# A two-layer graph attention and expert kernel: fewer dense tiles, two-pair visits in layer 2, whole-row edge gathers

## The edit

In layer 1 the dense tiles go from 13 to 10: 4 blocks instead of 5, 100 dense steps instead of 125, and 58 pairs instead of 46 (290 gathers for 230). In layer 2 they go from 14 to 13: still 7 blocks and 175 steps, but one tile in the last block, and 46 pairs instead of 42 (230 gathers for 210). A visit of layer 2 writes a 32-row tile of its bank instead of a 128-row tile with zero columns, and two pairs are visited in turn; a slot is given back when the visits of both are done. Block 0's scores have a buffer of their own, so block 1's are loaded before the table's stores. The edge keys of each group come by one indirect DMA instead of 12 and 20.

```diff
-NE, ND = 13, 14
+NE, ND = 10, 13
-GROUP_R = tuple(n * P // RUN for n in GROUP_V)
+GROUP_P = tuple(-(-n // WIN) * WIN for n in GROUP_N)
...
-PAIR1 = [28 + p * 86 // PAIRS for p in range(PAIRS)]
+PAIR1 = [26 + p * 71 // PAIRS for p in range(PAIRS)]
 PAIR2 = [3 + p * 164 // PAIRS2 for p in range(PAIRS2)]
...
+        vb0 = sb("vb0", [P, B1[0][1], HEADS, P])
+        erow = [orow[:, 3, :], orow[:, 4, :]] + [vb0[:, 0, k:k + 2, :].rearrange("p h n -> p (h n)") for k in (0, 2)]
...
-        W2 = [ring_a[:, W2_AT + k * W_PAIR:W2_AT + (k + 1) * W_PAIR].rearrange("p (e c) -> p e c", c=P) for k in range(P // PW)]
+        W2 = [ring_a[:, W2_AT + k * PAIR * PW:W2_AT + (k + 1) * PAIR * PW].rearrange("p (e c) -> p e c", c=PW) for k in range(P // PW)]
...
+        def visited(n, m):
+            if n < PAIRS:
+                return n * PAIR + m + 1
+            return (PAIRS + (n - PAIRS) // 2 * 2) * PAIR + 2 * (m + 1)
...
             def block_rows(b):
                 t0, k = B1[b]
-                sp.wait_ge(s_r, b * NT)
+                if b > 1:
+                    sp.wait_ge(s_r, b * NT)
...
             half_tile_rows(1)
+            block_rows(1)
             for t in range(NT):
                 sp.wait_ge(s_scl, t + 1)
...
             for g in range(2):
-                for k in range(GROUP_R[g]):
-                    pool.indirect_dma_start(Gk[g][0:GROUP_N[g], k * RUN:(k + 1) * RUN], None, runs,
-                                            bass.IndirectOffsetOnAxis(rows_i[0:GROUP_N[g], g, k:k + 1], 0)).then_inc(s_rg[g], 16)
+                pool.indirect_dma_start(Gk[g][0:GROUP_P[g], 0:GROUP_V[g] * P], None, runs,
+                                        bass.IndirectOffsetOnAxis(rows_i[0:GROUP_P[g], g:g + 1], 0)).then_inc(s_rg[g], 16)
...
                 for k in range(PAIR):
-                    after(pool, s_pv, before * PAIR + k + 1 if before >= 0 else 0)
+                    after(pool, s_pv, visited(before, k) if before >= 0 else 0)
...
-            pool.memset(ring_a[:, W2_AT:W2_AT + P // PW * W_PAIR], 0.0).then_inc(s_wz, 1)
...
-            def edge_pair2(p):
+            def edge_pairs2(p):
                 t, k = ND + p // (P // PW), p % (P // PW)
-                if k == 0 and t - 2 >= ND:
+                if p % (P // PW) == 0 and t - 2 >= ND:
                     pe.wait_ge(s_xb, NE + E2[t - 2] + 1)
-                pe.wait_ge(s_pw, PAIRS + p + 1)
-                pair2(PAIRS + p, lambda m: W2[k][:, m, :], bank[4 + t % 2], k == 0, p == last_pair2(t))
+                pe.wait_ge(s_pw, PAIRS + p + 2)
+                for m in range(PAIR):
+                    for o in (p, p + 1):
+                        k = o % (P // PW)
+                        ins = pe.matmul(bank[4 + t % 2][k * PW:(k + 1) * PW, 0:W2T], W2[k][:, m, :], slot_of(PAIRS + o)[0][:, m, 0:W2T],
+                                        start=(m == 0), stop=(m == PAIR - 1))
+                    ins.then_inc(s_pv, 2)
...
                     for p in PAIR2_AT.get(q2, ()):
-                        edge_pair2(p)
+                        if p % 2:
+                            edge_pairs2(p - 1)
```

More of the change, by code:

```diff
@@ L86 @@
 assert max(GROUP_N) <= P and DW * VISITS <= 512 and PAIR * P <= (PAD_ROWS - ROWS) * P
-assert LOOP_ROWS <= NE and (NW - EW) % 2 == 0 and B1[-1][0] + B1[-1][1] == NE
+assert PAIRS2 % 2 == 0 and LOOP_ROWS <= NE and (NW - EW) % 2 == 0 and B1[-1][0] + B1[-1][1] == NE
 assert MAX_TILES + NT + 1 <= SLOT_TILES and MAX_TILES < SLOT_COLS
@@ L194, in edge_row @@
 def edge_row(t):
[L195 to L200, removed]
+    return (t - NE) % 4
+for _t in range(NE, NT - 4):
+    _g, _h = (next(g for g in G1 if t in g.tiles) for t in (_t, _t + 4))
+    assert _g.turn[_g.tiles.index(_t)] - 1 < _h.norm[_h.tiles.index(_t + 4)]
+assert min(g.norm[0] for g in G1 if not g.dense) > NT
 for _b in range(len(B1) - 1):
@@ L338, in build @@
         iota_r = [iota_k] + [sb(f"iota_r{k}", [P, NT * (hi - lo)], f16) for k, (lo, hi) in enumerate(REACH) if k]
-        wbase = sb("wbase", [P, WCOLS])
         part_i = sb("part_i", [P, 1], i32)
@@ L356, in build @@
         r0_f = sb("r0_f", [P, 2])
-        rows_i = sb("rows_i", [P, 2, max(GROUP_R)], i32)
+        rows_i = sb("rows_i", [P, 2], i32)
         bad = sb("bad", [P, 4])
@@ L425, in build @@
         gd_f, glo_f, ghi_f, gkk_f = (spare[:, k * GCOLS:(k + 1) * GCOLS] for k in range(4))
+        wbase = spare[:, 4 * GCOLS:4 * GCOLS + WCOLS]
         a12 = spare[:, 0:4 * D].rearrange("p (l s c) -> p l s c", l=2, s=2)
@@ L695, in _ @@
             for q in range(END1):
-                if q % NT == 0 and 0 < q // NT < len(B1):
+                if q % NT == 0 and 1 < q // NT < len(B1):
                     block_rows(q // NT)
@@ L977, in _ @@
                 act.wait_ge(s_vb, t + 1)
-                act.activation(vb1[:, t, :, :], bank[7][:, :].rearrange("p (h n) -> p h n", h=HEADS), ACT.Copy).then_inc(s_vbs, 1)
+                act.activation(vb0[:, t, :, :], bank[7][:, :].rearrange("p (h n) -> p h n", h=HEADS), ACT.Copy).then_inc(s_vbs, 1)
             act.wait_ge(s_fl, 1)
@@ L1038, in _ @@
                         ins = act.activation(S1[q % SLOTS1][:, h * k * P:(h + 1) * k * P].rearrange("p (t n) -> p t n", n=P),
-                                             vb1[:, 0:k, h, :], ACT.Copy, scale=u1[:, s, h:h + 1])
+                                             (vb1 if b else vb0)[:, 0:k, h, :], ACT.Copy, scale=u1[:, s, h:h + 1])
                     ins.then_inc(s_r, 1)
@@ L1080, in hooks2 @@
                     else:
-                        act.wait_ge(s_pv, (PAIRS + last_pair2(t) + 1) * PAIR)
+                        act.wait_ge(s_pv, visited(PAIRS + last_pair2(t), PAIR - 1))
                         sums = bank[4 + t % 2]
@@ L1264, in _ @@
                 general_layer(0, HEADS, lambda s, h: slots[:, s, h * (CH + 1):(h + 1) * (CH + 1)], CH + 1)
[L1266 to L1269, removed]
             def pair_visit1(p, m):
@@ L1361, in rows_at @@
                         spread_rows(range(B2[what][0], B2[what][0] + B2[what][1]))
-            def edge_pair2(p):
-                t, k = ND + p // (P // PW), p % (P // PW)
-                if k == 0 and t - 2 >= ND:
+            def edge_pairs2(p):
+                t = ND + p // (P // PW)
+                if p % (P // PW) == 0 and t - 2 >= ND:
                     pe.wait_ge(s_xb, NE + E2[t - 2] + 1)
-                pe.wait_ge(s_pw, PAIRS + p + 1)
-                pair2(PAIRS + p, lambda m: W2[k][:, m, :], bank[4 + t % 2], k == 0, p == last_pair2(t))
+                pe.wait_ge(s_pw, PAIRS + p + 2)
[5 more added lines that the diff above has]
+                    ins.then_inc(s_pv, 2)
             def hooks2(q):
@@ L1464, in _ @@
             v.memset(bad[:, :], 0.0)
+            v.memset(rows_i[:, :], 0)
             v.wait_ge(s_pool, 7)
@@ L1468, in _ @@
             v.tensor_copy(iota_b[:, :], iota_w[:, 0:P])
-            v.tensor_scalar(wbase[:, :], iota_w[:, :], float(WIN), -1.0, ALU.mult, ALU.add)
             v.tensor_scalar(iota_k[:, :], iota_i[:, :], 1.0, None, ALU.add)
@@ L1509, in _ @@
             for g, n in enumerate(GROUP_N):
-                ins = v.tensor_scalar(rows_i[0:n, g, 0:GROUP_R[g]], iota_w[0:n, 0:GROUP_R[g]], r0_f[0:n, g:g + 1], None, ALU.add)
+                ins = v.tensor_copy(rows_i[0:n, g:g + 1], r0_f[0:n, g:g + 1])
             link(ins)
@@ L1611, in unpack @@
             def unpack():
-                v.wait_ge(s_rg[0], 16 * GROUP_R[0])
+                v.wait_ge(s_rg[0], 16)
                 r = slice(0, GROUP_N[0])
@@ L1631, in unpack_pairs @@
             def unpack_pairs():
-                v.wait_ge(s_rg[1], 16 * GROUP_R[1])
+                v.wait_ge(s_rg[1], 16)
                 v.wait_ge(s_ut, 1)
@@ L1734, in general_build @@
                 d_i, s_i, pk, (g_dl, g_ok) = dst_g[layer], src_g[layer], pk_g[layer], dl_g[layer]
+                v.tensor_scalar(wbase[:, :], iota_w[:, :], float(WIN), -1.0, ALU.mult, ALU.add)
                 at_once(v.memset(gd_f, float(NO_DST)), 1)
@@ L1861, in pair_weights2 @@
                 if p == 0:
-                    v.wait_ge(s_wz, 2)
+                    v.wait_ge(s_mm, Q1 * HEADS)
                 o = hits(n, False)
@@ L1868, in pair_weights2 @@
                 v.wait_ge(s_pe, p + 1)
-                after(v, s_pv, (n - P // PW + 1) * PAIR if p >= P // PW else 0)
-                w = W2[k][:, :, k * PW:(k + 1) * PW]
+                after(v, s_pv, visited(n - P // PW, PAIR - 1) if p >= P // PW else 0)
+                w = W2[k]
                 def of_edge(a):
@@ L1889, in hooks1 @@
                         X = XE[:, i, ds(bad1, 1), :]
-                        o, s_done = orow[:, edge_row(t), :], s_oe
+                        o, s_done = erow[edge_row(t)], s_oe
                     X = X.rearrange("p o (h c) -> p (o h) c", c=CH + 1)
@@ L1908, in hooks1 @@
                     after(v, s_T, NT + e - 3)
-                    o = orow[:, i, :] if g.dense else orow[:, edge_row(t), :]
```

(1 more changed line is left out.)

## What the kernel has to compute

```python
# x: (3125, 256); 53,125 edges sorted by dst; 625 more self-loops are added
h = gat(layernorm(x), W1, heads=4, ch=64)         # softmax over each node's edges of leaky_relu(es[src] + ed[dst])
h = relu(layernorm(h, ln_g, ln_b))
x = x + gat(h, W2, heads=1, ch=256)
# feed-forward: 8 experts, 256 -> 1024 -> 256, the 2 best of each node, weighted by the gate
x = x + ffn_top2(layernorm(x))
```

## Baseline

| what | us |
|---|---|
| profiled execution, its own time | 1368.81 |
| its span | 1367.1 |
| TensorE / VectorE / ScalarE / GpSimd busy | 1189.6 / 858.8 / 689.8 / 730.9 |
| row gathers of both layers (x440), busy | 404.8 + 88.9 |
| first / last gather of layer 1 starts | 138.49 / 526.74 |
| layer 1's last dense step is summed | 590.23 |
| layer 2's first rows wait ends | 623.15 |
| dense matmuls of layer 2, busy / mean (ns) | 175.0 / 394 |
| pair matmuls of layer 2, busy / mean (ns) | 99.5 / 383 |

### Its profile

One profiled execution on the slowest core, in us unless ns is written; L12 is line 12 of the kernel. 1 busy time (PEld: TensorE's weight loads), 2 busy tenths in 40 slices (PEclk: granted clock), 3 DMA queues, 4 the chain that ended last, 5 costly groups with the idle time before them and its releaser, 6 DMA issues.

```text
span 1367.1 us, 24489 instructions
## 1 busy us (share of the span) xinstructions
PE 1189.6 (87%) x7697; PEld 871.8 (64%) x7698; DVE 858.8 (63%) x2543; ACT 689.8 (50%) x1833; POOL 730.9 (53%) x652
## 2 busy tenths in 40 slices
PE   2857799879989998959899999974899999999997
PEld 1645343324433443437687888864899999999996
DVE  8769798889799988744677778777222222222222
ACT  1558676757676776834344344423333344334432
POOL 3700777667767773017777777700354445444543
PEclk9969899999999999978999999996999999999999
DMA  8011744744563482044565666630324243223221
GB/s 255 6 57 66 211 123 111 186 116 115 156 165 97 106 221 68 28 177 149 173 192 161 193 186 190 161 129 5 91 38 136 59 102 91 40 52 84 34 37 28
DMA packets 138064, 157.07 MB, mean 115 GB/s; under 512 B 59695, under 2 KB 117440, under 8 KB 137976
## 3 DMA queue, kind: packets, MB, share of 16 engines
q0 software_dynamic: 34528, 73.04, 22.3%
q1 hardware_dynamic: 101344, 81.57, 19.4%
q10 hardware_dynamic: 2104, 1.38, 0.4%
HBM read 121.19 MB, written 35.52 MB: 115 GB/s over the span
## 4 chain that ended last, share of the span: by engine, by line
PE 54%; DVE 23%; issue 8%; DMA 7%; POOL 5%; ACT 3%; POOLq 0%; DVEq 0%; SPq 0%; ACTq 0%
PE bank L1452 12%; PE bank L1444 12%; PE bank L1322 11%; PE bank L1396 7%; DVE ring_a L1931 4%; PE bank L1268 4%; DVE ohk L1659 3%; POOL h2t L778 3%; PE bank L1278 2%; DVE ohs L1655 2%; ACT ring_a L1038 2%; POOL arena L796 2%; DMA arena<-rows,idx_e 2%; DMA out_x<-ring_a,si 2%; PE bank L1305 2%
## 5 line engine op out<-in xcount | busy, mean ns | idle before, releaser
L796 POOL DMA_INDIRECT arena<-rows,idx_e x365 | 404.8, 1109 | 210.9 <-issue 101.9
L1322 PE MATMUL bank<-ring_a,slots 128*65 128x384 f32 (+1 forms) x1000 | 354.1, 463 | 37.5 <-DVE ring_a L1931 32.3
L1038 ACT ACTIVATE ring_a<-vbb,slots 128x384 f32<-128x384 f32 (+1 forms) x500 | 243.8, 562 | 17.0 <-DMA vbb<-v_rows 12.2
L1146 ACT ACTIVATE ring_a<-bank,cols 128x128 f32<-128x128 f32 x432 | 128.3, 371 | 158.3 <-PE bank L1444 158.1
L1322 PEld LDWEIGHTS bank<-ring_a,slots 128*65 128x65 f32 x1000 | 127.8, 144 | 116.8 <-issue 58.3
L1931 DVE SCALAR_TENSOR_TENSOR ring_a<-ring_a,arena 128x1536 f32<-128x1536 f32 (+1 forms) x125 | 191.9, 1536 | 16.0 <-ACT ring_a L1038 10.3
L1396 PE MATMUL bank<-h2t,ring_a 128*128 128x257 f32 x700 | 175.0, 394 | 14.0 <-DVE ring_a L1991 14.0
L1396 PEld LDWEIGHTS bank<-h2t,ring_a 128*128 128x128 f32 x700 | 132.1, 195 | 32.8 <-DVE ring_a L1991 15.8
L843 POOL DMA_INDIRECT gs<-gates,gk x54 | 51.4, 951 | 158.8 <-DVE gk L2083 151.9
L1444 PEld LDWEIGHTS bank<-ring_a,arena 128*128 128x128 f32 x1056 | 123.1, 192 | 1.7
L1444 PE MATMUL bank<-ring_a,arena 128*128 128x128 f32 x1056 | 123.2, 275 | 0.0
(11 more groups left out here) (303 smaller groups left out, 1712.3 us busy)
## 6 DMA issues: line engine op xcount, KB each, us to landing
counts_all<-arena SPq DMA_DIRECT2D x14, 800.0 KB
arena<-counts_all SPq DMA_DIRECT2D x14, 800.0 KB, 7.4
arena<-in_L_ffn_W SPq DMA_DIRECT2D x8, 1024.0 KB, 7.4
vbb<-v_pairs SPq DMA_DIRECT2D x23, 320.0 KB, 3.9
arena<-rows,idx_e POOLq DMA_INDIRECT x365
XB<-general_sums SPq DMA_DIRECT2D x38, 130.0 KB, 3.2
vbb<-in_L_ffn_W SPq DMA_DIRECT2D x4, 1024.0 KB, 5.0
spare<-in_L_ffn_W SPq DMA_DIRECT2D x4, 1024.0 KB, 7.3
```

Source lines behind the costliest of these rows:

```text
L796: pool.indirect_dma_start(to[:, k, 0:width], None, table, bass.IndirectOffsetOnAxis(idx_e[:, m * PAIR + k:m * PAIR + k + 1], 0)).then_inc( ...
L1038: ins = act.activation(S1[q % SLOTS1][:, h * k * P:(h + 1) * k * P].rearrange("p (t n) -> p t n", n=P), vb1[:, 0:k, h, :], ACT.Copy, scale ...
L1146: act.activation(hid[:, f, :], bank[HB[f // 2]][:, (f % 2) * P:(f % 2 + 1) * P], ACT.Gelu, bias=cols[:, ds(e * FC + f, 1)]).then_inc(s_hg, 1)
L1322: pe.matmul(bank[h][0:CH + 1, 0:w_], slots[:, s, h * (CH + 1):(h + 1) * (CH + 1)], S1[q % SLOTS1][:, h * w_:(h + 1) * w_], start=(s == 0), ...
```

## Forecast, written ahead of the run

GpSimd's row gathers were to replace the dense steps as layer 1's bound; 1371 us less 13 (layer 1 with the start) plus 2 (layer 2) gave about 1360 us, 8 in 10 between 1330 and 1392.

## Timing with the edit

Run time went up by 4.8%.

The changed kernel takes 1437.9 us (median of 9 runs, 1429.25 to 1442.53) against 1371.32 us: 1.0476 times as long, 95% interval 1.0452 to 1.0500. The profiled execution took 1437.41 us, its span is 1435.7 us.

The account below looks back on a forecast made before the run.

Parts of the forecast that it names:

- The start: Before layer 1: two DMAs replace 32 edge-key DMAs, freeing almost the whole wait; VectorE being busy, 8 us were counted.
- GpSimd as the new bound of layer 1: Layer 1: 290 gathers at 1.5 us replace dense steps as the bound, about 435 us, ending at about 565 us.
- some 12 us of steps: End of layer 1: dense steps following the last gather, taking the layer's end to 577 us against 590 before.
- The removed block: Layer 1: a 117 us dense block goes, mostly lost to GpSimd; 13 us remain, the start's 8 among them.
- Layer 2: Second layer: twenty more gathers add 28 us, shorter TensorE work and a shorter tail save; net 2 us longer.
- the added cost: Layer 2: twenty more gathers, at 1.4 us each including waits, add 28 us.
- both savings: Layer 2: most of the gathers' 16.2 us of waits for TensorE, and some 10 us off the tail.
- removing most of the 16.2 us that gathers waited for: Layer 2: matmuls in 32-column tiles shorten TensorE's work, removing most of the 16.2 us that gathers waited for it.
- The tail: End of layer 2: the last block has one tile instead of two, some 10 us off.
- The way to the other side: Layer 1: gathers keep half their TensorE waits, about 1.6 us each; layer ends 29 us later, kernel about 1389 us.

## Looking back

### Why the prediction was wrong

**The main cause.** The change moves work from dense tiles to edge tiles, and so onto GpSimd's row gathers, which then pace layer 1 and, in part, layer 2. With the tiles put back and all else of the change kept, the kernel takes 1363.1 us, so the shift of tiles costs 74.8 us. It has two parts.

The larger is the gathers, 60 more in layer 1 and 20 more in layer 2. The other is a wait that grew. ScalarE copies the sums of each edge tile into one of two buffers, the sums buffers, and stands still until VectorE has freed one. Four such buffers in place of two (the edit also leaves out unused loads into them) take the changed kernel to 1410.4 us, 27.5 us less, 23.7 of them in layer 1; with the old tiles they win 0.1 us. Leaving out 60 and 20 gathers as well takes another 40.4 us off layer 1 and 10.1 us off layer 2. The split depends on the order: with the gathers left out first, they take 29.4 and 16.7 us off the two layers, and the four buffers then 34.7 us off layer 1.

Both together give back the whole loss: the two layers then take 815.0 us, and 813.9 us with the old tiles and four buffers. This is a balance: layer 1 is 9.7 us shorter than with the old tiles, and layer 2 10.8 us longer. What makes layer 2 longer there stays open.

That GpSimd's own time makes the chain is read from the traces: with four buffers, 282 of the 289 gathers after the first start about 0.30 us after the last one's end, and in the kernel before the gather that starts at 618.28 us lands 4.87 us later, when three more have started. No run changed the transfers alone, so that they add nothing to a gather's 1.2 us is not shown.

**The start: right.** Two edge gathers for 32 were to win 8 us; the first row gather starts 7.6 us earlier (130.9 for 138.5 us). The reason given, that VectorE is busy for most of the start and keeps the rest of the wait, agrees (58.4 us of the first 70 after, 57.7 before), but the 8 us were set without a sum, so the near hit is partly luck.

**GpSimd as the new bound of layer 1: right in kind, wrong in size.** The prediction took 1.5 us a gather from busy time and issue gap, 435 us for 290, and 12 us of dense steps after them, so that the last dense step would end at 577 us. It ended at 629.7 us. The step that failed is this sum, in both of its terms.

The larger miss, 32.7 us, is the chain. The gathers took 467.7 us, 1.61 us each: busy 1.22 us as read, but with 25.4 us of waits for TensorE beyond the gaps, which the sum put at nothing (rounding 1.52 to 1.5 is most of the rest). With four sums buffers 5.4 us of these waits are left.

The other 19.1 us are the steps behind the chain: 31.1 us after the last gather, not "some 12 us of steps". Five of VectorE's dense operations were left then, so 12 us is 2.4 us for each, as if nothing but dense work stood in them. Before, the steps behind the last gather ran at 3.5 us each (56.2 us with 16 of VectorE's dense operations); after, at 6.2 us. In the trace the matmuls that build the counts, the pairs and the normalising of edge tiles all stand among these five, and a 4.1 us wait for ScalarE's copy of a pair.

**The missed wait.** The prediction looked only at the ring that the gathers fill and forgot the ring behind it, the two sums buffers. Pairs follow each other in 1.2 dense steps (71 steps for 58) instead of 1.9 (86 for 46), and the next tile's first pair reaches ScalarE before VectorE has freed one of the two sums buffers. Seven such waits made 61.4 us of ScalarE's idle time; before, five made 23.8 us, which cost nothing.

**The removed block.** The dense block that went was 117 us of the old layer 1, but only 21.1 us of it came back (79.2 to 58.1 us after the last gather). The rest of the layer was as long as its gathers, and these grew by 72.2 us. Even with the gathers held to the old number and four buffers, 25 dense steps less and twelve pairs more leave layer 1 only 9.7 us shorter (461.7 for 471.4 us). For a block is not only dense work: its dense matmuls were 45 us of TensorE's time (354.1 us for 1000 before, 308.8 us for 800 after), and of the 336 matmuls that build the counts, which stand between them, 312 stayed, since layer 2 uses the counts too.

**Layer 2: the added cost right, both savings wrong.** Twenty more gathers were to add 28 us, and their stretch grew by 31.3 us. (The 1.4 us a gather behind the 28 held the wait before the first one, 20.8 of the 84.5 us idle; without it a gather took 1.31 us.) But "removing most of the 16.2 us that gathers waited for" TensorE had nothing to remove. The timeline of the kernel before shows what these figures were made of, the first gather and then three later ones:

```profile
613.25 0.96 POOL L796 DMA_INDIRECT arena<-rows,idx_e  x1 [20.78 <-issue]
...
697.93 0.95 POOL L796 DMA_INDIRECT arena<-rows,idx_e  x1 [0.30 <-PE bank L1268]
699.19 0.95 POOL L796 DMA_INDIRECT arena<-rows,idx_e  x1 [0.30 <-PE bank L1268]
700.45 0.95 POOL L796 DMA_INDIRECT arena<-rows,idx_e  x1 [0.30 <-issue]
```

The gap is 0.30 us whether the row names TensorE or issue; after the first, none of the 210 gathers waited longer than 0.31 us. The 16.2 us were the usual gap of some 54 gathers, put down to TensorE. Its pair matmuls did get shorter: with the old tiles and the rest of the change, 420 of them were busy for 51.7 us instead of 99.5, and layer 2 took 346.2 us instead of 343.2. The tail was to lose 10 us and lost 5.8. So layer 2 became 25.4 us longer, not 2. With layer 1's tiles alone put back, layer 2 took 364.0 us, 17.8 us more than with both layers' tiles back; the other 7.6 us are not much beyond what two executions differ by.

**The way to the other side** was named: gathers that keep half of their waits for TensorE would cost 1.6 us each and the kernel 1389 us. They did cost 1.61 us, for that reason. The 1389 us, and the range up to 1392, were still short by the steps after the gathers (19 us) and by layer 2 (23 us).

### What to carry to other kernels

When work moves between two ways of doing it, add up the engine that the second way queues on, as a chain of its own with its issue gap, and compare that with the stage: a block of 117 us that ends behind a chain as long as the stage is worth only what sticks out behind the chain. Then go down every ring that the moved work passes, not the first alone, and ask which engine frees it and how many steps that engine has until the next use; pairs closer by a third turned a harmless ring of two into a loss of some 25 us. And a block that is dropped saves only its own work, not what was placed between its steps. Before a wait is counted as removable, look at single instances: idle time that equals the engine's usual issue gap is no wait.

### What the runs showed of the hardware

- **Gathers stretch beside VectorE.** In layer 1 after the change, 123 of the 290 row gathers on GpSimd overlap one of VectorE's 1.75 us operations on 1536 columns (counted from the two timelines); they take 1.52 us on average, 40 of them over 1.8 us. The other 167 take 1.00 us, and none is over 1.8. Before the change it was 1.36 us (146 gathers) and 1.01 us (84). The 40 long ones end at set distances behind VectorE: the 36 of them that overlap one such operation end 0.82 to 0.84, 1.23 to 1.24 or 1.62 to 1.64 us after it has ended, as if they had to wait for its end. Two rows of the timeline after, the second ending 1.23 us after the first:

```profile
587.52 1.74 DVE L1942 SCALAR_TENSOR_TENSOR ring_a<-ring_a,arena 128x1536 f32<-128x1536 f32 x1
...
588.41 2.08 POOL L806 DMA_INDIRECT vbb<-rows,idx_e  x1 [0.30 <-PE bank L1282]
```

  No run took that operation away, so the cause is argued, not shown. The Trainium skill, "Advanced Engine Details and Errata", Mode Summary of VectorE's performance modes, says that VectorE's second SBUF port is shared with GpSimd and that its two-port instructions and GpSimd's block each other. The stretched gathers would fit that if this operation, which reads two tensors, is one of the two-port instructions; no run here shows whether it is.

- **TensorE's clock fell after it idled, and matmuls took longer.** At one place in layer 1 TensorE waited 10.0 us, from 348.1 to 358.1 us, because ScalarE waited for a sums buffer. Busy time and granted clock (PEclk) around it, after the change:

```profile
346.00:357.00 11.00, 2.10 (x25) 0.85 (x23) 8.28 (x22) 0.00 (x0) 6.65 (x6) 0.74 0.36 104
358.00:361.00 3.00, 2.93 (x21) 1.24 (x22) 1.12 (x4) 2.57 (x7) 1.12 (x2) 0.50 0.16 41
363.00:367.00 4.00, 3.90 (x50) 1.57 (x43) 3.29 (x10) 3.51 (x9) 3.09 (x4) 1.00 0.57 135
```

  After the idle stretch the granted clock is 0.50, the level of 1.2 GHz, and a few us later 1.00, that of 2.4 GHz. Over layer 1 it was 0.87 after the change and 0.96 with the tiles back, and a dense matmul took 545 ns on average for 504. That the waits lower the clock is read from this one place; with four buffers it was still 0.89 to 0.90, and no run kept the clock up, so what it cost by itself is not known.
